# Last tile of a routed expert layer returned by a 0/1 product instead of a scatter, results read back, added and stored in halves

### Which function is being tuned?

```python
logits = jnp.einsum('bsd,ed->bse', x, gate_w)
probs = jax.nn.softmax(logits, axis=-1)
topk_probs, topk_idx = jax.lax.top_k(probs, TOP_K)          # TOP_K = 2
oh = jax.nn.one_hot(topk_idx, NUM_EXPERTS, dtype=x.dtype)   # 8 experts
h = jnp.einsum('bsd,fed,bske->bskf', x, w1, oh) + jnp.take(b1, topk_idx, axis=0)
y = jnp.einsum('bskf,def,bske->bskd', jax.nn.gelu(h), w2, oh) + jnp.take(b2, topk_idx, axis=0)
out = x_in + jnp.sum(y * topk_probs[..., None], axis=-2)    # x_in: ahead of the layer norm
```

### What was edited?

The last tile (NT - 1) is no longer scattered. DVE works out, for each of its 128 slots, the token that it belongs to, and a 0/1 matrix of slots against tokens (`last_places`); TensorE multiplies that matrix with the gated rows in eight products, and DVE adds their sum to `x2`. Since rows of `ys_dram` that belong to the last tile are no longer written, its first 2048 rows are filled with zeros by one more DMA behind the fills of `xs_dram`. The read of the two arrays waits for the tiles up to NT - 2 and comes as four DMAs of 256 KB, the first four token columns of both arrays and then the other four; additions and store go by the same halves.

```diff
+        last_oh = early_free.rearrange("p (t q) -> p t q", q=P)      # 1024 float32 per partition, in qS
+        last_col = arenaA[:, 3600:3612]
+        last_steps = arenaA[:, 3616:3624]
+        last_ramp = arenaA[:, 3632:3760]
...
@@ SyncE
                              fill[:, b:b + 1, :].broadcast_to([P, len(tiles), ROW])).then_inc(s["xs_fill"], 16)
+            sp.dma_start(ys_dram[0:PAIRS, :].rearrange("(j p) d -> p j d", p=P), fill[:, 0:1, 0:D].broadcast_to([P, PAIRS // P, D])).then_inc(s["xs_fill"], 16)
...
             for b in range(3):
-                sp.wait_ge(y_out[b], 16 * len([j for j in range(FIRST, NT) if j % 3 == b]))
-            sp.dma_start(back[0]..., ys_dram[0:S, :]...).then_inc(s["acc0"], 16)
-            sp.dma_start(back[1]..., ys_dram[S:2 * S, :]...).then_inc(s["acc1"], 16)
-            sp.wait_ge(s["fin"], 2)
-            sp.dma_start(out.rearrange("a (p t) d -> p (a t) d", t=QT), x2).then_inc(s["outs"], 16)
-            sp.wait_ge(s["outs"], 16)
+                sp.wait_ge(y_out[b], 16 * len([j for j in range(FIRST, NT - 1) if j % 3 == b]))
+            def half_back(half, landed):
+                ts = slice(4 * half, 4 * half + 4)
+                for k in range(2):
+                    sp.dma_start(back[k].rearrange("p (t d) -> p t d", d=D)[:, ts, :],
+                                 ys_dram[k * S:(k + 1) * S, :].rearrange("(p t) d -> p t d", t=QT)[:, ts, :]).then_inc(landed, 16)
+            half_back(0, s["acc0"])
+            half_back(1, s["acc1"])
+            for half in range(2):
+                ts = slice(4 * half, 4 * half + 4)
+                sp.wait_ge(s["fin"], 2 * half + 2)
+                sp.dma_start(out.rearrange("a (p t) d -> p (a t) d", t=QT)[:, ts, :], x2[:, ts, :]).then_inc(s["outs"], 16)
+            sp.wait_ge(s["outs"], 32)
@@ GpSimd
+            nc.gpsimd.iota(last_ramp, [[QT, P]], base=QT, ...).then_inc(s["tconst"], 1)
+            nc.gpsimd.iota(last_steps, [[-1, QT]], base=QT, ...).then_inc(s["tconst"], 1)
...
-            pool.wait_ge(s["xs_fill"], 16 * len(SPARE))
+            pool.wait_ge(s["xs_fill"], 16 * len(SPARE) + 16)
...
-            for j in range(FIRST, NT):
+            for j in range(FIRST, NT - 1):
                 pool.wait_ge(s["yacc"], j + 1)
@@ VectorE (each step of last_places waits for the one before)
+            def last_places():
+                number, above, token, at = (last_col[:, k:k + 1] for k in range(4))
+                wanted = last_col[:, 4:12]
+                nc.vector.tensor_copy(number, xs_sb[:, NT - 1, ROW - 1:ROW].bitcast(I32))
+                nc.vector.tensor_scalar(above, number, float(S), -float(S), ALU.is_ge, ALU.mult)
+                nc.vector.tensor_tensor(token, number, above, ALU.add)
+                nc.vector.tensor_scalar(wanted, last_steps, token, None, ALU.add)
+                nc.vector.tensor_tensor(last_oh, wanted...broadcast_to([P, QT, P]), last_ramp...broadcast_to([P, QT, P]), ALU.is_equal)
             for j in range(FIRST, NT):
                 ...
+                if j == NT - 2:
+                    last_places()
                 gated(j)
...
+            nc.vector.tensor_tensor(x2, x2, bank[:, 0:2, :]..., ALU.add)
-            for k in range(2):
-                dve.wait_ge(s["acc0" if k == 0 else "acc1"], 16)
-                nc.vector.tensor_tensor(x2, x2, back[k]..., ALU.add).then_inc(s["fin"], 1)
+            for half in range(2):
+                ts = slice(4 * half, 4 * half + 4)
+                dve.wait_ge(s["acc1" if half else "acc0"], 32)
+                for k in range(2):
+                    nc.vector.tensor_tensor(x2[:, ts, :], x2[:, ts, :], back[k]...[:, ts, :], ALU.add).then_inc(s["fin"], 1)
@@ ScalarE
-            act.wait_ge(s["xs_fill"], 16 * len(SPARE))
+            act.wait_ge(s["xs_fill"], 16 * len(SPARE) + 16)
@@ TensorE, behind the last tile
+            pe.wait_ge(s["T_sb"], NT)
+            pe.wait_ge(s["own"], 9 + FIRST)
+            pe.wait_ge(s["yacc"], NT)
+            for t in range(QT):
+                last = mm(bank[:, t // 4, (t % 4) * P:(t % 4 + 1) * P], last_oh[:, t, :], ysb[:, (NT - 1) % 3, :], start=True, stop=True)
+            last.then_inc(s["b2ps"], 1)
```

More of the change, by code:

```diff
@@ L202, in build @@
         ysb = tail[:, 3608:3992].rearrange("p (b d) -> p b d", b=3)
+        early_free = qS[:, 0:2, :].rearrange("p g q -> p (g q)").bitcast(F32)
         offset = arenaA[:, 3304:3304 + FIRST]
@@ L350, in _ @@
             for b in range(3):
-                sp.wait_ge(y_out[b], 16 * len([j for j in range(FIRST, NT) if j % 3 == b]))
-            sp.dma_start(back[0].rearrange("p (t d) -> p t d", d=D), ys_dram[0:S, :].rearrange("(p t) d -> p t d", t=QT)).then_inc(s["acc0"], 16)
-            sp.dma_start(back[1].rearrange("p (t d) -> p t d", d=D), ys_dram[S:2 * S, :].rearrange("(p t) d -> p t d", t=QT)).then_inc(s["acc1"], 16)
-            sp.wait_ge(s["fin"], 2)
-            sp.dma_start(out.rearrange("a (p t) d -> p (a t) d", t=QT), x2).then_inc(s["outs"], 16)
-            sp.wait_ge(s["outs"], 16)
+                sp.wait_ge(y_out[b], 16 * len([j for j in range(FIRST, NT - 1) if j % 3 == b]))
[11 more added lines that the diff above has]
+            sp.wait_ge(s["outs"], 32)
         @block.gpsimd
@@ L493, in _ @@
                            allow_small_or_imprecise_dtypes=True).then_inc(s["tconst"], 1)
+            nc.gpsimd.iota(last_ramp, [[QT, P]], base=QT, channel_multiplier=0,
+                           allow_small_or_imprecise_dtypes=True).then_inc(s["tconst"], 1)
+            nc.gpsimd.iota(last_steps, [[-1, QT]], base=QT, channel_multiplier=0,
+                           allow_small_or_imprecise_dtypes=True).then_inc(s["tconst"], 1)
             for k in range(2):
@@ L1014, in _ @@
                 nc.vector.tensor_scalar(y_first[:, j, :], y_first[:, j, :], xs_sb[:, j, D:D + 1], None, ALU.mult).then_inc(s["y_gated"], 1)
+            def last_places():
+                number, above, token, at = (last_col[:, k:k + 1] for k in range(4))
+                wanted = last_col[:, 4:12]
+                dve.wait_ge(s["tconst"], 11)
+                dve.wait_ge(xs_in[len(XS_CUTS) - 1], 16)
+                nc.vector.tensor_copy(number, xs_sb[:, NT - 1, ROW - 1:ROW].bitcast(I32)).then_inc(s["own"], 1)
+                dve.wait_ge(s["own"], 5 + FIRST)
+                nc.vector.tensor_scalar(above, number, float(S), -float(S), ALU.is_ge, ALU.mult).then_inc(s["own"], 1)
+                dve.wait_ge(s["own"], 6 + FIRST)
+                nc.vector.tensor_tensor(token, number, above, ALU.add).then_inc(s["own"], 1)
+                dve.wait_ge(s["own"], 7 + FIRST)
+                nc.vector.tensor_scalar(wanted, last_steps, token, None, ALU.add).then_inc(s["own"], 1)
+                dve.wait_ge(s["own"], 8 + FIRST)
+                nc.vector.tensor_tensor(last_oh, wanted.rearrange("p (t a) -> p t a", a=1).broadcast_to([P, QT, P]),
+                                        last_ramp.rearrange("p (a q) -> p a q", a=1).broadcast_to([P, QT, P]), ALU.is_equal).then_inc(s["own"], 1)
             for j in range(FIRST, NT):
@@ L1022, in _ @@
             nc.vector.tensor_tensor(x2, x2, bank[:, 6:8, :].rearrange("p a (t d) -> p (a t) d", d=D), ALU.add).then_inc(s["b2ps"], 1)
-            dve.wait_ge(s["b2ps"], 2)
-            for k in range(2):
-                dve.wait_ge(s["acc0" if k == 0 else "acc1"], 16)
-                if k == 1:
-                    dve.wait_ge(s["fin"], 1)
-                nc.vector.tensor_tensor(x2, x2, back[k].rearrange("p (t d) -> p t d", d=D), ALU.add).then_inc(s["fin"], 1)
+            dve.wait_ge(s["b2ps"], 3)
+            nc.vector.tensor_tensor(x2, x2, bank[:, 0:2, :].rearrange("p a (t d) -> p (a t) d", d=D), ALU.add).then_inc(s["b2ps"], 1)
+            dve.wait_ge(s["b2ps"], 4)
+            for half in range(2):
+                ts = slice(4 * half, 4 * half + 4)
+                dve.wait_ge(s["acc1" if half else "acc0"], 32)
+                for k in range(2):
+                    if k == 1:
+                        dve.wait_ge(s["fin"], 2 * half + 1)
+                    nc.vector.tensor_tensor(x2[:, ts, :], x2[:, ts, :], back[k].rearrange("p (t d) -> p t d", d=D)[:, ts, :], ALU.add).then_inc(s["fin"], 1)
         @block.scalar
```

### Where does the old version spend its time?

The page is one execution under the profiler, slowest core; times in us unless marked ns, Lnnn a source line. Parts: engine busy times, 40 slices in busy tenths (PEclk is TensorE's granted clock), DMA queues, the critical chain, the costliest instruction groups (busy, mean ns, idle before and its releaser), DMA issues.

```text
span 299.6 us, 6554 instructions
## 1 busy us (share of the span) xinstructions
PE 258.2 (86%) x1955; PEld 129.8 (43%) x1958; DVE 178.8 (60%) x460; ACT 225.6 (75%) x366; POOL 83.5 (28%) x137
## 2 busy tenths in 40 slices
PE   1589988999999999999999999987789998999930
PEld 1555645221212121212221212126578997999920
DVE  3799985454636364545455545667696926676623
ACT  3458786999999999999999999971788414546610
POOL 8894005100101010101010103203027862764530
PEclk9999999999999999999999999999899999999985
DMA  6999973101010101010101010499201118111114
GB/s 205 323 404 401 345 170 83 31 20 44 0 44 0 44 5 39 12 32 13 31 13 31 13 31 13 114 419 213 49 11 44 38 56 211 56 47 38 35 50 186
DMA packets 29028, 29.32 MB, mean 98 GB/s; under 512 B 15357, under 2 KB 22929, under 8 KB 28880
## 3 DMA queue, kind: packets, MB, share of 16 engines
q1 hardware_dynamic: 27552, 26.21, 28.8%
q0 software_dynamic: 1456, 2.86, 3.1%
HBM read 21.62 MB, written 7.45 MB: 97 GB/s over the span
## 4 chain that ended last, share of the span: by engine, by line
PE 43%; ACT 23%; issue 9%; DVE 8%; POOL 8%; DMA 6%; ACTq 2%; DVEq 0%; SPq 0%; POOLq 0%
PE bank L1415 11%; ACT arenaB L1113 11%; PE bank L1434 10%; ACT w2T L1113 10%; POOL xs_dram L504 6%; PE bank L1562 4%; PE bank L1570 4%; PE bank L1283 4%; PE bank L1245 2%; POOL ys_dram L508 2%; DMA ys_dram<-arenaB,mask_u 2%; DMA x_sb<-in_x_dram 1%; DMA arenaA<-ys_dram 1%; DMA mask_u<-xs_dram 1%; PE bank L1525 1%
## 5 line engine op out<-in xcount | busy, mean ns | idle before, releaser
L784 DVE TENSOR_TENSOR arenaA<-bank,arenaA 128x512 f32<-128x512 f32 x80 | 55.3, 691 | 55.9 <-PE bank L1434 55.9
L1113 ACT ACTIVATE arenaB<-bank 128x1024 f32<-128x1024 f32 x80 | 78.2, 1075 | 0.5 <-PE bank L1415 0.5
L1113 ACT ACTIVATE w2T<-bank 128x1024 f32<-128x1024 f32 x80 | 76.5, 1094 | 0.0
L1415 PE MATMUL bank<-qS,keys 64*128 64x512 bf16 x330 | 59.3, 385 | 6.4
L1415 PEld LDWEIGHTS bank<-qS,keys 64*128 64x128 bf16 x330 | 14.3, 93 | 90.5 <-ACT arenaB L1113 44.9
L1155 ACT ACTIVATE mask_u<-bank,arenaB 128x128 f32<-128x128 f32 x92 | 26.0, 370 | 29.3 <-PE bank L1562 29.3
L424 POOL CAST keep<-flags 128x1 f32 x12 | 3.2, 269 | 144.7 <-DVE arenaC L674 123.5
L1434 PE MATMUL bank<-arenaB,vcur 128*32 128x512 f32 x320 | 42.6, 605 | 0.1
L1434 PE MATMUL bank<-w2T,vcur 128*32 128x512 f32 x320 | 42.6, 605 | 0.0
L1562 PE MATMUL bank<-arenaB 128*128 128x128 f32 x184 | 24.7, 279 | 1.3 <-DVE arenaB L970 1.3
L1570 PE MATMUL bank<-arenaB,mask_u 128*128 128x128 f32 x184 | 24.5, 276 | 0.7 <-ACT mask_u L1155 0.7
(11 more groups left out here) (324 smaller groups left out, 360.7 us busy)
## 6 DMA issues: line engine op xcount, KB each, us to landing
mask_u<-in_L_ffn_w_dram SPq DMA_DIRECT2D x2, 2048.0 KB, 10.5
mask_u<-in_mask_BxSxS_bk_dram SPq DMA_DIRECT2D x6, 560.5 KB, 12.5
ctx_sb<-in_ctx_dram SPq DMA_DIRECT2D x3, 768.0 KB, 13.3
qS<-qparts_dram SPq DMA_DIRECT2D x4, 448.0 KB
mask_u<-in_mask_BxSxS_bk_dram SPq DMA_DIRECT2D x6, 240.0 KB, 10.8
keys_in<-kparts_dram SPq DMA_DIRECT2D x40, 32.0 KB
xs_dram<-w1T SPq DMA_DIRECT2D x3, 390.0 KB, 15.1
mask_u<-in_mask_BxSxS_bk_dram SPq DMA_DIRECT2D x1, 1121.0 KB, 7.9
```

Source lines behind the costliest of these rows:

```text
L784: nc.vector.tensor_tensor(a, bank[:, 4 + k % 2, :], a, ALU.add).then_inc(s["ac"], 1)
L1113: nc.scalar.activation(probs[u % 8], bank[:, b:b + 2, :].rearrange("p a b -> p (a b)"), ACT.Exp, scale=SCALE).then_inc(s["ex"], 1)
L1415: last = mm(bank[:, score_bank(u, hides) + a, :], keys[rows, g, :], qS[rows, g, cols], start=not hides, stop=True, tile_position=(64 * a, 0))
```

### What were the times without the change?

| | |
|---|---|
| median of 3 runs | 302.0 us (301.39 to 306.68) |
| profiled execution | 301.35 us, span 299.6 us |
| busy: PE, ACT, DVE, POOL | 258.2, 225.6, 178.8, 83.5 us |
| tiles with arrived rows (PE busy 22.41 of 23.00 us) | 262 to 285 us of the span |
| reads of 512 KB, from issue to landing (issued at 290.37 and 290.75 us) | 3.6 and 4.4 us |
| from the last matmul's gating to the last store's issue | 287.38 to 296.61 us |

### What did the forecast say?

The end was taken as bound by a chain from the last expert tile's scatter through DRAM reads, adds and store. Gains of 0.7 us up to the last add and 0.3 us in the store, about 1 us, gave 300.9 us, range 299.3 to 302.7.

### Did it help?

The edit hardly moved the run time (-0.37%).

The changed kernel takes 300.68 us (median of 12 runs, 299.63 to 304.39) against 301.57 us before (12 runs, 300.83 to 306.68). The ratio is 0.9963 with a 95% interval of 0.9949 to 0.9978: 0.7 to 1.5 us faster, well inside 2%.

What follows compares the result with a forecast made beforehand.

Steps and rivals of the forecast that it cites:

- the earlier read: At the kernel's end: the first read is issued near 289.6 us instead of 290.37, 0.8 us earlier.
- about 0.1 us lost between it and the last add: Reads and adds at the end: first read 0.8 us earlier, but last add's end near 295.9 instead of 296.6, 0.7 kept.
- The scatter leaves the chain: At the end: reads wait for the second-last tile's scatter, which starts at 286.51 us, 1.50 us earlier; not all kept.
- The 0/1 matrix in the way of that scatter: Before the second-last tile's gating: five new DVE operations, 2.2 us in a 1.44 us gap, delay its scatter about 0.75 us.
- The product hidden behind the reads: At the end: eight matmuls, about 1 us, and a DVE add of about 1.2 us fit in the 5.17 us wait.
- Four reads in place of two: Reads at the end: 1 MB still takes about 4.8 us from first issue to last landing, ending near 294.4 us.
- The adds in halves: After the reads: first half's adds, 2 x 0.63 us, lie mostly under the reads; second half's end near 295.9 us.
- The store in halves: Last store: carries half the bytes and should save about 0.3 us more.
- The zero fill off the path: Behind DMAs filling the queues to 212 us: 6 us at 166 to 186 GB/s, ends near 218, before first use at 218.55.
- the way to a slower kernel, a late fill: Fill lands after 222.4 us, holding up first scatter and chain, say 3 us, giving 304 us; slower by over 2%: 0.03.

### Why the prediction held, step by step, and the step that missed

The measured outcome, 0.37% faster (interval 0.22% to 0.51%), has one main cause: the last tile's scatter no longer stands between the last gating and the reads. The first read is issued 5.18 us after the start of the third-last tile's gating instead of 6.27 us, 1.09 us earlier. The tail, from the start of that gating to the end of the span, is 15.50 us in the kernel before. With the last tile returned by the product but reads, adds and store left whole it is 14.59 us, and with the whole change 14.27 us, so 0.91 of the 1.23 us come from the scatter and 0.32 us came with the halves.

The forecast was 300.9 us, the median is 300.68 us. That the two are so close is in part luck. The forecast was added up from 0.8 us for the earlier read, about 0.1 us lost between it and the last add, and 0.3 us for the store, 1.0 us in all. The traces have 1.09 us, a loss of 0.45 us and 0.59 us, 1.23 us in all: two gains were put too low, and a loss was all but left out. The forecast also started from 302.0 us, the median of three runs, where twelve gave 301.57 us; so a gain of 1.1 us was forecast and 0.9 us measured.

- **The scatter leaves the chain.** It was forecast that the reads would wait for a scatter that starts 1.50 us earlier. That holds: in the kernel with the matrix worked out one tile later, where nothing delays that scatter, the first read is issued 4.70 us into the tail, 1.57 us ahead of the 6.27 us of before. Of these, 1.50 us are the earlier start of the scatter (2.41 us into the tail instead of 3.91). In the changed kernel the delay of the next point takes 0.48 us of it back.
- **The 0/1 matrix in the way of that scatter.** Forecast: 2.2 us of work in a gap of 1.44 us, a delay of 0.75 us. Measured: the gating starts at 2.26 instead of 1.79 us, a delay of 0.47 us. The term was sized too large: the four tiny steps took 0.85 us from the start of the first to the start of the matrix, not 0.96; the gating followed 1.14 us behind the start of the matrix, not 1.21; and the first step started while the gating ahead of it was still in its last 0.1 us. With the matrix worked out one tile later the delay was gone, the tail fell to 13.83 us, and the kernel took 299.89 us (ratio to before 0.9935, interval 0.9908 to 0.9963).
- **The product hidden behind the reads.** It was forecast as about 1 us, read from "x8, 0.91 us" for the down product. That was a misreading with no consequence here: that group holds four calls of two records each. The eight calls gave 16 records and 2.02 us. They and their add were still over 1.76 us before the adds of the first half began. With the matrix one tile later this margin was 0.52 us.
- **Four reads in place of two.** It was forecast that 1 MB takes 4.8 us from first issue to last landing either way. This step missed. The fourth read is issued 1.32 us after the first (294.63 against 293.31) and lands 3.9 us later, 5.2 us in all: 0.45 us more than in the kernel before, and 0.2 to 0.4 us more than in the other kernels with two reads (4.9 to 5.0 us). In the kernel before with only its reads, adds and store cut in halves, reads and adds together took 6.77 us instead of 6.22. With whole reads put back in the changed kernel they took 6.31 us instead of 6.67.
- **The adds in halves.** They overlap the reads as forecast, but behind the last landing there are still two dependent adds of 0.69 us, 1.4 us in all, where there was one whole add of 1.23 us and the forecast had two of 0.63. So nothing is won on that side.
- **The store in halves.** Forecast 0.3 us, measured 0.6: 3.01 to 2.42 us from the last add's end, and 3.01 to 2.43 us in the kernel before with only the halves. The error here and that in the reads nearly cancel. There the halves left the tail at 15.48 us and the time at 301.65 us against 301.77 us; behind the product they took 0.32 us off the tail. The Trainium skill, "DMA: Bandwidth & Descriptors", section "Anatomy of one DMA — SWDGE (gpsimd) path", gives a fixed part and bytes / 436e9 for a DMA issued from GpSimd; its fixed part would be 2.0 us. The stores here are issued from SyncE: 512 KB took 2.6 us and 256 KB 2.0 us from issue to landing, which is the same slope (0.6 us for 256 KB), with about 1.4 us fixed by an estimate from these two rounded figures (2.6 - 2 x 0.6).
- **The zero fill off the path.** Forecast to take 6 us and end near 218 us, with the first use at 218.55 us. In the kernel before with only the fill added it landed at 215.4 us, 3.4 us before the first use there (218.87), and the time was 301.83 us against 301.77 us; in the changed kernel it landed 2.8 us before the first use. The rate was taken too low: with the fill the queues moved 216 GB/s from 208 to 210 us, 228 from 210 to 212 (154 in the kernel before) and 333 from 212 to 214, not 166 to 186. So it seems that part of the fill moved beside the DMAs ahead of it, and the rest faster than they did. So the way to a slower kernel, a late fill, did not open.

What stays open: the timed ratios set only the changed kernel and the one with the matrix one tile later apart from the kernel before; the variants among each other are told apart by their traces, one profiled execution each. That the product without the halves is faster than before is shown by the cuts of its trace, not by its timed ratio (0.9950 to 1.0012). The kernel before has reads and adds of 6.22 us where the three other kernels with whole reads have 6.31 to 6.37 us; terms of this kind are known to about 0.15 us.

### What carries over to other kernels?

When a scatter and a read back end a kernel, taking the last producer's scatter out can be worth its spacing to the one before (here 1.5 us), provided that the work which replaces it isn't put ahead of the scatter that becomes the last: working the 0/1 matrix out one tile later was worth 0.44 us of the tail, about half of the 0.91 us that taking out the scatter had given. Cutting a read into halves pays only if what follows the last landing gets shorter by more than the added issues cost; here cutting the final store paid 0.6 us, and cutting the reads and adds lost 0.3 to 0.5 us. Before reading a matmul's price from "xN", count how many records one call makes (two, in this float32 kernel).

### What did the runs show that was not expected?

- Reads issued one behind the other from SyncE started 0.37 to 0.48 us apart, and the last landing came with them: 5.2 to 5.3 us after the first issue for 1 MB in four reads (three kernels), against 4.8 to 5.0 us in two (four kernels).
- Two adds of 512 elements with a semaphore wait between them started 0.73 us apart (296.96 and 297.69 us). Two that did not depend on each other and had no wait between them took 1.29 us together, 0.69 us the first, so the second started about 0.6 us after it.
- A DMA of 1 MB in 512-byte pieces behind eight others was issued in 2.1 us and landed 10.0 us after its issue began (10.1 to 11.6 us in the four other kernels that have it), and nothing behind it waited for it: the first scatter of rows came at 222.74 us, against 222.42 us in the kernel before and 222.94 us in a kernel without the fill.
